# Cross attention in chunks of four heads over four tiles, with probabilities normalised before the product with V

## The diff under test

Cross attention now works on a chunk of four heads over all four tiles of a group. A unit of scores is two tiles by four heads. ScalarE's exponential also returns the row's sum, VectorE inverts it, and GpSimd multiplies the probabilities (128 x 1024 and 128 x 208 elements for each unit) before they are transposed. The product has V stationary (128 x 32 for a head, each in its own strip of 32 output partitions) and 512 columns of transposed probabilities moving; one more fp32 product with a block matrix of V serves context rows 128 to 153 of the four heads. Its result is already transposed, so the turning of `o` is gone, and the column of ones too. The identity is added to Wv, and bv goes into a row of the W2 operand, so that the value product and the experts' product share one PSUM accumulation and ScalarE copies it out; `val`, `skip` and their additions on VectorE and GpSimd are gone. The product with Wo and the second layernorm move from stage A to stage M, the value product to stage F, and the first scores to stage Q.

```diff
+                dve.tensor_copy(ctx_vm[:, b, :], bank[b][:])
+                src = bank[4 + b][0:CREM, :].rearrange("p (c r d) -> p c r d", c=C, r=4)
+                for r in range(4):
+                    last = dve.tensor_copy(ctx_vr[32 * r:32 * r + CREM, b, :, r * DH:(r + 1) * DH], src[:, :, r, :])
                 last.then_inc(c_v_kept, 1)
...
-        scores.0 xq.2 x2T.0 exps.0 xq.3 ranks v.0 gate_exp split.0
-        scores.1 weigh pT.0.0 pT.0.1 gate.0 pT.0.2 exps.1 x2T.1 pv.0
-        scores.2 pT.1.0 pT.1.1 v.1 pT.1.2 exps.2 pv.1 hT.0 split.1
-        scores.3 pT.2.0 pT.2.1 w2.0 pT.2.2 oT.0 skip.0 exps.3 gate.1 hT.1 y.0 x2T.2 pv.2 wo.0
-        scores.4 pT.3.0 pT.3.1 w2.1 pT.3.2 hT.2 skip.1 exps.4 x2.0 v.2 y.1 pv.3 split.2
-        scores.5 pT.4.0 pT.4.1 w2.2 pT.4.2 oT.1 skip.2 exps.5 gate.2 hT.3 y.2 x2T.3 pv.4 wo.1
-        scores.6 pT.5.0 pT.5.1 v.3  pT.5.2 x1T.0 exps.6 x2.1 pv.5 x1T.1 split.3
-        scores.7 pT.6.0 pT.6.1 w2.3 pT.6.2 oT.2 skip.3 exps.7 gate.3 y.3 pv.6 x1T.2 wo.2
-        pT.7.0 pT.7.1 pT.7.2 x1T.3 tanh x2.2 pv.7
-        xq.0 oT.3 xq.1 moments wo.3 x2.3
+        pT.0.0 pT.0.1 xq.3 norm.1 qe.3 pT.0.2 scores.2 x1T.0 wo.0 exps.2.0 wa.0 wo.1 exps.2.1 wa.1 x2.0 ranks gate_exp split.0
+        pT.1.0 pT.1.1 wo.2 norm.2 x1T.1 wa.2 pT.1.2 scores.3 x1T.2 x2.1 wo.3 exps.3.0 wa.3 pv.0 x2.2 exps.3.1 oT.0 x2.3
+        pT.2.0 pT.2.1 yv.0 norm.3 weigh hT.0 pT.2.2 scores.4 x1T.3 yw.0 ye.0 xq.0 exps.4.0 qe.0 exps.4.1 split.1
+        pT.3.0 pT.3.1 yv.1 norm.4 ys.0 hT.1 pT.3.2 scores.5 x2T.0 yw.1 ye.1 y.0 pv.1 exps.5.0 exps.5.1 oT.1
+        pT.4.0 pT.4.1 yv.2 norm.5 ys.1 hT.2 pT.4.2 scores.6 x2T.1 yw.2 ye.2 y.1 gate.0 exps.6.0 ga.0 exps.6.1
+        pT.5.0 pT.5.1 yv.3 norm.6 ys.2 hT.3 pT.5.2 scores.7 x2T.2 yw.3 ye.3 y.2 pv.2 exps.7.0 exps.7.1 oT.2 split.2
+        pT.6.0 pT.6.1 gate.1 norm.7 ys.3 x2T.3 ga.1 pT.6.2 scores.0 xq.1 qe.1 y.3 gate.2 exps.0.0 ga.2 exps.0.1 split.3
+        pT.7.0 pT.7.1 xq.2 norm.0 qe.2 pT.7.2 scores.1 gate.3 exps.1.0 ga.3 pv.3 exps.1.1 oT.3 moments tanh
     """
...
     STAGE = {step: stage for stage, steps in {
-        "Q": "x1T xq.0 xq.1",
-        "A": "xq.2 xq.3 scores exps pT pv oT wo x2",
-        "M": "x2T v skip gate tanh moments",
-        "F": "ranks gate_exp weigh hT w2 y",
+        "Q": "x1T xq.0 xq.1 xq.2 qe.0 qe.1 qe.2 scores.0 scores.1 exps.0.0 exps.0.1 exps.1.0 exps.1.1 norm.0",
+        "A": "xq.3 qe.3 scores exps norm pT pv oT",
+        "M": "wo wa x2 x2T gate ga tanh moments",
+        "F": "ranks gate_exp weigh hT yv yw ye ys y",
         "W": "split"}.items() for step in steps.split()}
...
+            for at in (E * INNER + 16, E * INNER + 40):
+                pool.memset(hid[:, :, at:at + 1], 1.0).then_inc(constants, 1)
+            pool.wait_ge(constants, 10)
+            pool.wait_ge(ready[2].loaded, 16)
+            for c in range(C):
+                square_part = ready[2].whole[:, c, c * P:(c + 1) * P]
+                pool.tensor_tensor(square_part, square_part, ident[:], ALU.add).then_inc(identity_added, 1)
...
-                    if what == "w2":
+                    if what == "norm":
+                        g = q if t == 0 else a
+                        k = t % 2
+                        pool.wait_ge(inv_ready, g * NH + t + 1)
+                        inverse = inv_sum[:, k, :].unsqueeze(2)
+                        main, end = probs[k][:, :, 0:P], probs[k][:, :, P:CTX]
+                        pool.tensor_tensor(main, main, inverse.broadcast_to([P, HALF, P]), ALU.mult) \
+                            .then_inc(probs_ready, 1)
+                        pool.tensor_tensor(probs_end[k][:, :, 0:CREM], end, inverse.broadcast_to([P, HALF, CREM]),
+                                           ALU.mult).then_inc(probs_ready, 1)
+                    elif what == "ys":
...
-                    elif what == "skip":
-                        product_out(pool, kind, i, "v", t)
-                        if f is not None:
-                            product_out(pool, kind, i, "w2", t)
-                        pool.tensor_tensor(skip[:, t, :], val[:, t, :], x2[:, t, :], ALU.add).then_inc(skip_ready, 1)
...
+                        for t2 in range(2):
+                            t = 2 * pair + t2
                             for r in range(4):
                                 rows = slice(32 * r, 32 * r + 32)
-                                last = pe.matmul(scores[:, r, c2 * CTX:(c2 + 1) * CTX],
+                                last = pe.matmul(scores[:, r, t2 * CTX:(t2 + 1) * CTX],
                                                  qT[rows, c, t * P:(t + 1) * P], kT[rows, c, :],
                                                  start=True, stop=True, skip_group_check=True)
...
                     elif what == "pT":
                         k = part[0]
                         if k == 0:
-                            pe.wait_ge(exp_done, a * (EXPS * NH) + EXPS * (at + 1))
+                            pe.wait_ge(probs_ready, a * (2 * NH) + 2 * at + 2)
                         out = tr_bank(what, at, k)
-                        src, width = (probs[at % 2], CTX) if k < 2 else (probs_end[at % 2], P)
-                        for j in range(4 if k < 2 else 2):
-                            col = (4 * k % 8 + j) * width
-                            last = pe.transpose(out[:, j * P:(j + 1) * P], src[:, col:col + P], ident[:])
+                        if k < 2:
+                            for r in range(4):
+                                last = pe.transpose(out[:, r * P:(r + 1) * P], probs[at % 2][:, 4 * k + r, 0:P], ident[:])
+                        else:
+                            ends = probs_end[at % 2][:].rearrange("p j n -> p (j n)")
+                            for t2 in range(2):
+                                last = pe.transpose(out[:, t2 * P:(t2 + 1) * P], ends[:, t2 * P:(t2 + 1) * P], ident[:])
                         last.then_inc(tr_full, 1)
                     elif what == "pv":
                         if at == 0:
                             pe.wait_ge(values_in, 32 * (a + 1))
+                        turned = dict(bank_use("tr", kind, i, "pT", 2 * at + 1, k) for k in range(3))
+                        for k, n in turned.items():
+                            pe.wait_ge(tr_free[k], n + 1)
                         out = mm_bank(what, at)
-                        half = at % 2
-                        tr_out("pT", at, 0)
-                        tr_out("pT", at, 1)
-                        turned = pT[at % 2]
-                        for j in range(HALF):
-                            h = half * HALF + j
-                            pe.matmul(out[:, j * VB:(j + 1) * VB], turned[:, j, :], vm[:, h * VB:(h + 1) * VB],
-                                      start=(j == 0), stop=False, skip_group_check=True)
-                        tr_out("pT", at, 2)
-                        for four in range(2):
-                            w = 4 * VB
-                            at_v = (2 * half + four) * w
-                            last = pe.matmul(out[:, four * w:(four + 1) * w], turned[:, HALF + four, :],
-                                             vr[:, at_v:at_v + w], start=False, stop=True, skip_group_check=True)
...
+                        for r in range(4):
+                            h = 4 * at + r
+                            pe.matmul(out[r * DH:(r + 1) * DH, :], vm[:, h * DH:(h + 1) * DH], pT[:, r, :],
+                                      start=True, stop=False, skip_group_check=True)
+                        pe.matmul(out[:], vr[:, at, :], pT[:, 4, :], start=False, stop=True, skip_group_check=True) \
+                          .then_inc(mm_full, 1)
+                    elif what == "wo":
+                        if at == 0:
+                            pe.wait_ge(oT_ready, m * C + C)
+                        out = mm_bank(what, at)
+                        for c in range(C):
+                            last = product(pe, out[:], [h[:, c, at * P:(at + 1) * P] for h in oT], [h[:, c, :] for h in wo],
+                                           c == 0, c == C - 1)
                         last.then_inc(mm_full, 1)
-                    elif what == "oT":
...
-                        turn(o[:], C, what, at)
...
+                    elif what == "yv":
+                        out = mm_bank(what, at)
+                        for c in range(C):
+                            product(pe, out[:], [h[:, c, :] for h in x2T[at]], [h[:, c, :] for h in wv], c == 0, False)
+                    elif what == "yw":
+                        k, _ = use("mm", kind, i, "yv", at)
+                        out = mmp[k]
...
                     elif what == "exps":
-                        act.wait_ge(s_out, a * NH + at + 1)
-                        for j in range(HALF):
-                            head = probs[at % 2][:, j * CTX:(j + 1) * CTX]
+                        g = q if at < 2 else a
+                        act.wait_ge(s_out, g * NH + at + 1)
```

(110 more changed lines are left out.)

245 lines of the change are left out of this document (110 added, 135 removed).

## What the kernel has to compute

```python
# cross attention, H = 16 heads, D = 32, k and v from the context (154 rows)
scores = jnp.einsum('nqhd,nkhd->nhqk', q, k)
scores = jnp.where(mask == 0, jnp.float32(NEG), scores)
attn = jax.nn.softmax(scores / jnp.sqrt(jnp.float32(D)), axis=-1)
out = jnp.einsum('nhqk,nkhd->nqhd', attn, v).reshape(N, Sq, E)
return out @ Wo.T
# mixture
V = jnp.einsum('bsh,dh->bsd', x, Wv) + bv
...
    out = h @ W2[e].T + b2[e]
    delta = delta + out * we[:, None]
return (Vf + delta).reshape(V.shape)
# the layer
x = _layernorm(x + _L0_attn_ref(x, ...), axis=-1)
x = _layernorm(x + _L0_xattn_ref(ctx_1024, ctx_1024, x, mask, ...), axis=-1)
x = _layernorm(x + _L0_ffn_ref(x, ...), axis=-1)
```

## The kernel as it stood

| | |
|---|---|
| median of 3 runs | 2936.38 us (2936.29 to 2939.11) |
| the profiled execution, its own time | 2939.05 us |
| its span | 2937.4 us |
| mean granted TensorE clock | 0.969 |
| PE, PEld (weight loads) busy | 2753.4 us (94%), 2299.1 us (78%) |
| DVE (VectorE) busy | 1533.3 us (52%) |
| ACT (ScalarE) busy | 1074.0 us (37%) |
| POOL (GpSimd) busy | 491.8 us (17%) |

### One profiled run, no edit

How to read it: one execution, slowest core, us unless ns; L and a number is a source line. 1 busy time by engine, 2 the same in 40 slices (tenths; PEclk the granted TensorE clock), 3 DMA queues, 4 the chain that set the end, 5 groups by cost and what they waited for, 6 DMA issues and landing times.

```text
span 2937.4 us, 49122 instructions
## 1 busy us (share of the span) xinstructions
PE 2753.4 (94%) x16424; PEld 2299.1 (78%) x16424; DVE 1533.3 (52%) x5043; ACT 1074.0 (37%) x2467; POOL 491.8 (17%) x755
## 2 busy tenths in 40 slices
PE   8999999999999999977999999999999999999984
PEld 4878877887788888866888877787788777877873
DVE  2433343334433343333566766677666666676665
ACT  1322222212222232114554544454445444454530
POOL 2101010100110011010112221222122222212123
PEclk9999999999999999997999999999999999999997
DMA  3210011001100110021111011101110111011000
GB/s 139 98 40 29 29 62 47 29 22 60 57 29 26 51 58 33 22 92 52 43 39 57 27 44 42 56 27 47 42 52 27 47 45 49 27 47 49 31 22 29
DMA packets 60005, 134.06 MB, mean 46 GB/s; under 512 B 7602, under 2 KB 10803, under 8 KB 59828
## 3 DMA queue, kind: packets, MB, share of 16 engines
q1 hardware_dynamic: 43316, 77.54, 8.4%
q0 software_dynamic: 16512, 54.45, 5.3%
HBM read 94.30 MB, written 37.65 MB: 45 GB/s over the span
## 4 chain that ended last, share of the span: by engine, by line
PE 38%; DVE 7%; ACT 5%; issue 4%; POOL 1%; DMA 0%; DVEq 0%; SPq 0%; ACTq 0%; POOLq 0%
PE p_mmp L56 8%; PE p_mmp L57 8%; PE p_mmp L58 8%; PE p_mmp L1061 5%; PE p_trp L1049 4%; ACT post_probs L1132 3%; PE p_trp L997 3%; DVE post_probs L1201 2%; PE p_scores L1037 2%; PE p_mmp L1067 1%; DVE post_x2T_lo L1183 1%; DVE post_hid L1302 1%; ACT post_pT L1125 1%; PE p_mmp L1095 0%; DVE post_x1T_lo L1183 0%
## 5 line engine op out<-in xcount | busy, mean ns | idle before, releaser
L1125 ACT ACTIVATE post_pT<-p_trp 128x512 f32<-128x512 f32 (+1 forms) x384 | 192.9, 525 | 481.2 <-PE p_trp L1049 480.1
L1132 ACT ACTIVATE post_probs<-post_probs,post_shift 128x154 f32<-128x154 f32 x1024 | 334.2, 411 | 53.7 <-DVE post_shift L1205 53.5
L537 ACT ACTIVATE attn_pT_hi<-a_trp 128x512 fp32r<-128x512 f32 (+3 forms) x160 | 85.0, 532 | 555.4 <-PE a_trp L464 555.4
L1201 DVE CUSTOM_DVE_ANT_0 post_probs<-p_scores,post_mask_row 128x154 f32<-128x154 f32 x1024 | 253.2, 313 | 63.8 <-issue 42.7
L1061 PEld LDWEIGHTS p_mmp<-post_vm,post_pT 128*128 128x128 f32 x2048 | 244.4, 195 | 3.0 <-issue 1.7
L1061 PE MATMUL p_mmp<-post_vm,post_pT 128*128 128x33 f32 x2048 | 243.6, 275 | 0.7 <-ACT post_pT L1125 0.3
L56 PE MATMUL scores<-attn_xT_hi,attn_qT_lo 128*128 128x512 f32 (+3 forms) x640 | 231.7, 362 | 7.4 <-issue 4.8
L58 PE MATMUL scores<-attn_xT_hi,attn_qT_hi 128*128 128x512 f32 (+3 forms) x640 | 232.4, 363 | 0.0
L57 PE MATMUL scores<-attn_xT_lo,attn_qT_hi 128*128 128x512 f32 (+3 forms) x640 | 232.3, 363 | 0.0
L56 PE MATMUL a_mmp<-attn_v_hi,attn_pT_lo 128*128 128x512 f32 x544 | 222.8, 410 | 1.8 <-DVE attn_pT_lo L613 1.8
L621 DVE CUSTOM_DVE_ANT_0 attn_probs<-scores,attn_alibi 128x512 f32<-128x512 f32 (+3 forms) x160 | 97.9, 612 | 234.5 <-PE scores L58 224.1
(11 more groups left out here) (223 smaller groups left out, 6290.4 us busy)
## 6 DMA issues: line engine op xcount, KB each, us to landing
attn_x_in<-xT_tiles_in SPq DMA_DIRECT2D x64, 256.0 KB, 2.7
attn_res<-x_rows_in POOLq DMA_DIRECT2D x64, 256.0 KB, 2.9
x<-attn_res POOLq DMA_DIRECT2D x64, 256.0 KB, 2.4
post_x<-x SPq DMA_DIRECT2D x16, 1024.0 KB, 6.9
post_x_res<-x SPq DMA_DIRECT2D x64, 256.0 KB, 3.3
result<-post_y POOLq DMA_DIRECT2D x64, 256.0 KB, 2.4
post_kT<-ctx_kT SPq DMA_DIRECT2D x16, 308.0 KB, 3.5
post_vm<-ctx_vm SPq DMA_DIRECT2D x16, 264.0 KB, 2.8
```

The source lines that it names most:

```text
L1125: act.activation(pT[at % 2][:, first:first + heads, :], trp[k][:, 0:heads * P].rearrange("p (c n) -> p c n", c=heads), ACT.Copy) \
L1132: act.activation(head, head, ACT.Exp, bias=shift[:, at % 2, j:j + 1], scale=float(DH) ** -0.5).then_inc(exp_done, 1)
L1201: dve.tensor_tensor_reduce(probs[n % 2][:, j * CTX:(j + 1) * CTX], scores[:, j // 2, at:at + CTX], mask_row[:], 1.0, CUT, ALU.add, ALU.max ...
```

## Forecast, written ahead of the run

The prediction took TensorE to set the pace in the second part's 16 groups: about 11.5 us saved a group, 184 us in all, less 30 us taken back, gives 2782 us, 8 times in 10 between 2715 and 2880 us.

## On the chip

Faster: a run takes 2.2% less time than it did.

| | before | after |
|---|---|---|
| median | 2936.34 us | 2872.01 us (2868.87 to 2873.7, 4 runs) |
| ratio of after to before | | 0.9784 (95% interval 0.9772 to 0.9797) |
| span of the profiled execution | 2937.4 us | 2867.4 us |
| mean granted clock | 0.969 | 0.954 |

A forecast was written before the change was run, and what follows sets the result against it.

The forecast's parts named there:

- the four heads' products run side by side: Product with V, second part: column strips run at once like row strips, a chunk 1.8 us; if they queue, 17.6 us.
- A saving of 11.5 us of TensorE's time in each group: Second part: product with V and turning `o` fall from 18.6 us a group to 7 us.
- the saving, 184 us over 16 groups: TensorE, setting the pace of the second part, saves 184 us in all; only 16 us if column strips queue.
- put off the path: VectorE in the second part, 68 of 100 us busy, loses about 10 us a group outside TensorE's path.
- the 154 us that were forecast: Whole run: TensorE's 184 us saving with 30 us taken back, giving 2782 us.
- neither ScalarE nor GpSimd should bound: Second part, each group: ScalarE ends near 60 of 85 us with the sums' reads, GpSimd near 42 us.
- The forecast's guess for a sum: ScalarE's read of row sums: 0.2 us for each of 64 exponentials in a group.
- The way to slower, a loop of about 13 us for each unit of scores: Mask, exponentials, inversion, GpSimd's multiplication loop over eight units: 104 us a group, about 3,060 us; slower by over 0.2%: 0.13.
- The 30 us kept back for a longer drain: Taken back for ScalarE's later transposed copies and a longer drain, as Wo and value products move to later stages.
- the forecast of 2782 us: Predicted time of the whole run, 8 times in 10 between 2715 and 2880 us; chance of faster by over 0.2%: 0.84.

## Looking back

### Why the forecast was right in its direction and wrong in its size

**That the four heads' products run side by side: right.** The forecast priced the product with V of a chunk, four heads over four tiles, at 1.8 us if the four 32-column strips of TensorE run at once. The trace after shows 1.96 us. The Trainium skill, "TensorE: Matmul & The Clock Gate", in the section on why this matters for your kernels, says that small-M matmuls whose outputs start at 32-partition steps run concurrently, and gives 2.38 times for three of them. The trace agrees and shows four here: eight records of 605 ns mean in 0.99 us, where one full-width product of two records takes 0.97 us, so four strips cost the time of one.

**A saving of 11.5 us of TensorE's time in each group: nearly right.** Before, a group paid 17.2 us for the product with V and 1.4 us for turning its result, 18.6 us; after, 7.8 us. That is 10.8 us less in each of 16 groups. TensorE's busy time from 1600 to 2700 us falls by 8.8 us: 1039.3 of 1100 us at 96.4 us a group is 91.1 us, and 983.0 of 1100 us at 92.1 us a group is 82.3 us.

**That the saving, 184 us over 16 groups, would shorten the run by its own length: wrong, and this is the step that failed.** A group became 4.3 us shorter, not 10.8. TensorE's idle time rose from 5.3 to 9.8 us a group, which takes 4.5 us back. The remaining 2.0 us are the difference between 10.8 us and the 8.8 us by which its busy time fell: the rest of its work got longer, at a granted clock that went from 0.98 to 0.94. The records of the scores, the same work in both kernels, show half of it: 75.2 us for 1472 of them before, 90.2 us for 1536 after, which is 51 and 59 ns each, or 1.0 us for the 128 of a group.

**Where it goes.** The forecast judged by means: VectorE, busy for 68 of 100 us and losing about 10 us a group, was put off the path. The mean did fall, by 9.3 us a group (744.9 and 668.7 us in 1100). But the change makes the attention result of all four tiles complete at once, so the four products with Wo, the four residual additions with their statistics and the norms follow each other at the head of the next iteration, where the expert ranks and weights and three of the four x1 transposes stand as well. In the 30 us from VectorE's first operation there to the hidden rows of tile 0, VectorE is 80% busy in one in-order queue and TensorE idle for 7.9 us. The end of the longest wait, in the timeline of the kernel after (start, length, idle before):

```profile
2170.51 0.20 DVE L1237 RECIPROCAL post_inv_sum<-post_row_sum 128x8 f32<-128x8 f32 x1
2170.79 1.90 POOL L958 TENSOR_TENSOR post_probs<-post_probs,post_inv_sum 128x1024 f32<-128x1024 f32 x1 [1.41 <-DVE post_inv_sum L1237]
2171.24 1.50 DVE L1319 TENSOR_TENSOR post_weight<-post_rank,post_den 128x32 f32<-128x32 f32 x1
2172.65 0.54 POOL L960 TENSOR_TENSOR post_probs_end<-post_probs,post_inv_sum 128x208 f32<-128x208 f32 x1
2172.77 0.45 DVE L1321 TENSOR_SCALAR post_half_w<-post_weight 128x32 f32<-128x32 f32 x1
...
2173.91 1.22 DVE L1326 SCALAR_TENSOR_TENSOR post_hid<-post_hid,post_gate 128x1024 f32<-128x1024 f32 x1
2175.17 1.23 DVE L1328 TENSOR_TENSOR post_hid<-post_hid,post_half_w 128x1024 f32<-128x1024 f32 x1
...
2176.45 0.90 PE L1018 MATMUL p_trp<-ident,post_hid 128*128 128x128 f32 x3 [4.25 <-DVE post_hid L1328]
```

What TensorE saves just before that stretch turns into waiting, and inside it about half does, as the doubled product below shows.

**What shows it.** Computing the product with V twice adds 8.2 us of TensorE's time to a group and makes it only 4.2 us longer; the whole run then takes 2935.2 us, the time of before. Half of TensorE's time counts. Of the 4.0 us that do not, most belong to the head of an iteration: the doubled product just ahead of the stretch cost 1.78 us, and the next interval was 1.81 us shorter; the one inside cost 1.01 us of its 2.05. Another 0.76 us were taken up at the place of a third, where TensorE had been waiting for ScalarE. The fourth was paid in full, 2.05 us. In the other direction, 2.6 us of VectorE's gate work left out of the stretch saved 2.07 us a group and 30 us of the run. Moving three norms of 0.5 us out of it, with all arithmetic kept, saved 1.0 us a group (7.5 us of the run by the medians, with 95% intervals that just meet).

**The main cause.** The kernel is faster since its work on TensorE is shorter, and TensorE is 98% busy in two thirds of an iteration; with 8.2 us of product work a group put in again, the run is 63 us longer and the whole gain is gone. It is 64 us faster and not the 154 us that were forecast, as in the other third TensorE waits for VectorE's queue and what feeds it (7.9 idle us in a stretch of 30.2) and runs at a lower clock (0.84 there).

**That neither ScalarE nor GpSimd should bound: half wrong.** Neither sets the pace alone, yet their length is felt. Without the reading of sums a run was 50 us faster (an exponential takes 0.41 us from one start to the next, 0.33 us before, so 5 us a group, of which 2.9 us were paid). With GpSimd multiplying one column instead of 128 it was 32 us faster, 2.3 us of 15 us a group. About 1.5 us of that is not the length of the multiplication itself but two small operations of VectorE in its queue, which take 1.50 and 0.45 us beside it and 0.19 and 0.18 us in the kernel before. The forecast's guess for a sum was 0.2 us; the record of the read is 187 ns long, but it overlaps and adds 0.08 us.

**The way to slower, a loop of about 13 us for each unit of scores: did not come.** In the forecast, mask, exponentials, inversion and GpSimd's multiplication would follow each other so that a group takes 104 us. Five of the eight units follow the one before in 9.0 to 9.4 us, with TensorE idle for 0.65 us at most, and cutting 1.9 us from each multiplication left these five as they were.

**The 30 us kept back for a longer drain: not there.** From the last small exponential of the gate to the end are 36.8 us before and 33.7 us after, and from the second part's first matmul to the first such exponential 198.7 and 198.1 us. By luck the reserve stood for a part of what was lost elsewhere, and the forecast of 2782 us still lay 90 us too low.

**A second theory that fell.** After the result it seemed that TensorE only asks too early for the hidden rows of the experts, which VectorE weighs: with their transposes later, with other products ahead, the wait for them fell from 59.3 to 4.8 us in 1100 us, and the run took 2866 us instead of 2872, no clear difference, since waits for the next results of VectorE and ScalarE took its place. With the gate's exponential moved behind two copies as well it took 2873 us.

**What stays open.** How the stretch divides between VectorE's queue and the chain of exponentials that feeds it was not separated: work taken from VectorE there pays two thirds (1.0 of 1.5 us) to four fifths (2.07 of 2.6 us) of its length, work taken from ScalarE all over a group about half. No run stands between the two kernels: the moved stages also ended waits of the kernel before (33.2 and 12.8 us in 1100 us, for low parts of x2), and what they gave is not separated from what the strips gave. What part of the 2.0 us is the clock was not measured by itself. A form with the four tiles' additions spread over the iteration, as it was before, would need a second buffer for the attention result and was not tried.

### What to carry to other kernels

Here a saving on the engine that sets the pace was paid where that engine is full, and in part or not at all where it waits: read the busy time by stretches of one iteration, not over the span, and ask where the change puts the work of the others. A form that finishes four tiles at once also releases four tiles' worth of their additions and norms at once; count that burst for each engine, next to what else stands at that point of an in-order queue. To learn what a stretch is worth, take work out of it and put work in on either side: in two runs here that moved the place of a wait, the wait moved along.

### What the runs showed of the hardware

- Four fp32 products of 128 x 32 stationary and 512 moving columns, each to its own 32 output partitions, took 0.99 us together, and one of 128 x 128 took 0.97 us.
- GpSimd's multiplication of 128 x 1024 by a broadcast factor took 1.90 us, less than twice the 1.26 us of its 128 x 512 addition before. Beside it, VectorE's product of 128 x 32 elements took 1.50 us; with GpSimd's multiplication cut to one column it took 0.30 us, and 0.19 us in the kernel before, with no GpSimd instruction beside it. In all 14 groups where it met the full multiplication it ended 0.04 to 0.05 us after it, as if held until GpSimd's instruction was over. The operation behind it, which multiplies one tile by a constant, took 0.45 instead of 0.18 us and ended 0.04 us after GpSimd's next instruction. The Trainium skill, "GPSIMD Engine Reference", in its table of properties, says that GpSimd's SBUF interfaces are shared with VectorE, with contention for VectorE instructions with two SBUF inputs; the trace agrees, as this product reads both from SBUF.
- The granted clock fell after idle time: TensorE was busy for 2.75 us of 2155 to 2160 us, and from 2160 to 2165 us it got 0.50, the 1.2 GHz level, though it was busy throughout; from 2165 to 2170 us it had 0.99 again, nearly the 2.4 GHz level.

```profile
2155.00:2160.00 5.00, 2.75 (x16) 1.85 (x14) 4.50 (x15) 1.85 (x6) 1.03 (x3) 0.83 0.35 105
2160.00:2165.00 5.00, 5.00 (x28) 4.11 (x28) 4.51 (x23) 1.17 (x4) 3.13 (x4) 0.50 0.20 52
2165.00:2170.00 5.00, 5.00 (x28) 2.94 (x28) 3.66 (x7) 4.73 (x19) 0.95 (x2) 0.99 0.08 18
```
